# Later places in the front for SyncE's loads and VectorE's first transposes

### What does this kernel compute?

```python
xn = _layernorm(x)
# attention
x = xn @ W_qkv + b_qkv                        # 4096 tokens x 768
x = x.reshape(Bv, HEADS, Sv, -1)              # a head takes whole tokens: 64 tokens make its 1024 rows of 48
q, k, v = jnp.split(x, 3, axis=-1)            # 16 columns each
qk = jnp.einsum('bhse,bhte->bhst', q, k) * scale
attn = jax.nn.softmax(qk + mask, axis=-1)     # causal
sa = jnp.einsum('bhst,bhte->bhse', attn, v).reshape(Bv, Sv, -1)
attention = sa @ W_out + b_out
# feed-forward
s = jnp.einsum('bnd,d->bn', xn, routing_token)
...                                           # light for all tokens, heavy for 256 of each batch entry
out = x_in + attention + feed_forward
```

### What was edited?

In the list of SyncE, the loads of queries and keys of blocks 1 to 3 move from tiles 10, 14 and 20 to 13, 17 and 22; the loads of values from 26 and 27 to 27 and 29; the light weights from 16 to 18; the stores of the pieces of blocks 1 and 2 from 17 and 23 to 19 and 24, and their loads by two or three tiles (part 1 of block 1 from 21 to 23); the store and the load of the maxima of block 0 by one tile each. On VectorE the transposes of blocks 1 and 2 move from tiles 13 and 18 to 16 and 20; ScalarE's first piece follows two tiles behind each (`P_AT`). Block 0 keeps its places. No transfer and no arithmetic is added or dropped.

```diff
-    T_AT = {5: 0, 13: 1, 18: 2}
+    T_AT = {5: 0, 16: 1, 20: 2}
     P_AT = {t + 2: f for t, f in T_AT.items()}
...
             for t in range(NT):
                 store_qkv(t)
-                if t in (2, 10, 14, 20):
-                    load_qk((2, 10, 14, 20).index(t))
-                elif t in (26, 27):
-                    load_v((26, 27).index(t))
-                elif t == 16:
+                if t in (2, 13, 17, 22):
+                    load_qk((2, 13, 17, 22).index(t))
+                elif t in (27, 29):
+                    load_v((27, 29).index(t))
+                elif t == 18:
                     load_light()
-                elif t in (6, 17, 23):
-                    store_pieces((6, 17, 23).index(t))
+                elif t in (6, 19, 24):
+                    store_pieces((6, 19, 24).index(t))
                 elif t == 8:
                     load_pieces(0, 0)
                     load_pieces(0, 1)
-                elif t in (19, 24):
-                    load_pieces((19, 24).index(t) + 1, 0)
-                elif t in (21, 25):
-                    load_pieces((21, 25).index(t) + 1, 1)
-                elif t == FIRST_DONE + 3:
+                elif t in (21, 26):
+                    load_pieces((21, 26).index(t) + 1, 0)
+                elif t in (23, 28):
+                    load_pieces((23, 28).index(t) + 1, 1)
+                elif t == FIRST_DONE + 4:
                     store_m(0)
-                elif t == FIRST_DONE + 4:
+                elif t == FIRST_DONE + 5:
                     load_m(0)
```

### What does the profiler show before the change?

How to read it: one execution, slowest core, us unless ns; L and a number is a source line. 1 busy time by engine, 2 the same in 40 slices (tenths; PEclk the granted TensorE clock), 3 DMA queues, 4 the chain that set the end, 5 groups by cost and what they waited for, 6 DMA issues and landing times. The chain is left out here.

```text
span 705.6 us, 12334 instructions
## 1 busy us (share of the span) xinstructions
PE 660.3 (94%) x3923; PEld 291.7 (41%) x3923; DVE 563.1 (80%) x1587; ACT 392.4 (56%) x876; POOL 380.6 (54%) x774
## 2 busy tenths in 40 slices
PE   4995999899999999989999999999999999999995
PEld 2552555333333333323323333333333434678675
DVE  4853888899999999999999999999999595563211
ACT  2331322387877777728858868777776565230210
POOL 4663550358858657657886755554543274431603
PEclk9997999899999999979999999999999999999999
DMA  8675999769786676795999648458484261956512
GB/s 274 195 183 159 230 237 235 173 134 153 136 140 138 90 139 103 97 145 94 164 152 150 122 87 120 74 54 118 79 159 35 42 123 34 207 107 163 106 60 30
DMA packets 259776, 92.48 MB, mean 131 GB/s; under 512 B 229808, under 2 KB 245328, under 8 KB 256592
## 3 DMA queue, kind: packets, MB, share of 16 engines
q1 hardware_dynamic: 258176, 89.60, 65.9%
q0 software_dynamic: 1536, 2.10, 1.7%
HBM read 56.65 MB, written 35.01 MB: 130 GB/s over the span
## 5 line engine op out<-in xcount | busy, mean ns | idle before, releaser
L1268 DVE CUSTOM_DVE_ANT_0 ps<-ps,maskrow 128x640 f32<-128x640 f32 (+7 forms) x512 | 375.3, 779 | 27.6 <-PE ps L1034 26.0
L904 ACT ACTIVATE strips<-ps 128x512 f32<-128x512 f32 (+1 forms) x608 | 313.0, 577 | 111.0 <-PE ps L1076 88.7
L1034 PE MATMUL ps<-QTk,QTq 96*128 96x512 bf16 (+3 forms) x768 | 190.5, 337 | 22.6 <-DVE mx L1268 15.4
L1076 PE MATMUL ps<-QTq,QTk 99*128 99x512 bf16 (+3 forms) x768 | 185.4, 331 | 1.5 <-DMA QTq<-m_d 0.6
L1094 PE MATMUL ps<-strips,vext 128*32 128x512 f32 (+3 forms) x1536 | 162.0, 497 | 0.9 <-DVE oT L1291 0.4
L1034 PEld LDWEIGHTS ps<-QTk,QTq 96*128 96x128 bf16 x768 | 53.7, 98 | 170.9 <-DVE mx L1268 137.2
L1076 PEld LDWEIGHTS ps<-QTq,QTk 99*128 99x128 bf16 x768 | 68.4, 98 | 88.3 <-ACT strips L904 40.2
L1747 POOL TENSOR_SCALAR_AFFINE_SELECT strips<-strips 128x512 f32<-128x512 f32 x128 | 79.4, 636 | 41.6 <-ACT strips L904 41.2
L994 PE MATMUL ps<-shared,xrT 128*128 128x384 f32 (+1 forms) x256 | 94.9, 503 | 0.1
L1268 DVE DVE_READ_ACCUMULATOR2_ANT mx<- 128x1 f32 x512 | 72.3, 141 | 0.0
L1640 POOL TENSOR_TENSOR r<-qkT,pieces 128x1024 f32<-128x1024 f32 x16 | 34.1, 2132 | 50.2 <-ACT pieces L883 41.9
(11 more groups left out here) (154 smaller groups left out, 668.3 us busy)
## 6 DMA issues: line engine op xcount, KB each, us to landing
pieces_d<-pieces SPq DMA_DIRECT2D x64, 192.0 KB, 3.5
qk<-qkv_d SPq DMA_DIRECT2D x64, 128.0 KB, 3.9
qkv_d<-shared SPq DMA_DIRECT2D x16, 384.0 KB, 4.0
QTq<-pieces_d SPq DMA_DIRECT2D x16, 384.0 KB, 5.1
QTk<-pieces_d SPq DMA_DIRECT2D x16, 384.0 KB, 7.6
QTq<-pieces_d SPq DMA_DIRECT2D x16, 256.0 KB, 5.7
QTk<-pieces_d SPq DMA_DIRECT2D x16, 256.0 KB, 8.3
vext<-qkv_d SPq DMA_DIRECT2D x16, 256.0 KB, 5.8
```

The source lines that it names most:

```text
L904: nc.scalar.activation(dst, src, ACT.Exp, scale=SCALE).then_inc(exp_done, 1)
L1034: mm = pe.matmul(psM[:, s, at:at + n], QTq[0:W, f % 3, c * 1024 + qb * P:c * 1024 + (qb + 1) * P], QTk[0:W, f % 3, c * 1024 + k0:c * 1024 ...
L1076: mm = pe.matmul(psE[:, (NE * q + j) % ES, k * n:(k + 1) * n], QTk[0:W + 3, q % 3, c * 1024 + kb * P:c * 1024 + (kb + 1) * P], QTq[0:W + 3 ...
L1268: ins = nc.vector.tensor_tensor_reduce(scores, scores, maskrow[:, 1024 - n:1024], 1.0, MASKED, ALU.add, ALU.max, mx[:, f % 2, 8 * c + qb:8 ...
```

### How long did it take before?

| | |
|---|---|
| time, median of 3 runs | 706.35 us (704.91 to 706.52) |
| the profiled execution: span | 705.6 us |
| TensorE (PE) busy | 660.3 us, 94% |
| VectorE (DVE) busy | 563.1 us, 80% |
| ScalarE (ACT) busy | 392.4 us, 56% |
| GpSimd (POOL) busy | 380.6 us, 54% |
| hardware DMA queue, share of 16 engines | 65.9% |

### What was predicted before the run?

The prediction took TensorE to bind the front and summed -3.5 + 2.6 + 0.5 + 2.3 to about +1.9 us, giving 708.2 us, range 702.8 to 712.5.

### Faster or slower?

Change in run time: +0.93%.

| | before | after |
|---|---|---|
| time, median of 4 runs | 706.43 us (704.91 to 707.99) | 713.30 us (713.09 to 715.85) |
| the profiled execution: span | 705.6 us | 714.1 us |
| VectorE's idle time ahead of its row maxima, all of the run | 27.6 us | 39.1 us |
| TensorE's idle time ahead of the scores, all of the run | 1.5 us | 6.1 us |

The ratio after to before is 1.0093, with a 95% interval from 1.0068 to 1.0118: about 6.6 us slower. The instructions are the same 12334. The profiled execution of the kernel after is the longest of its four runs (715.85 us, the others 713.09 to 713.44), so what its rows add up to can lie some 2 us above the timed loss.

A forecast was written before the change was run, and what follows sets the result against it.

The forecast's parts named there:

- The first wait for pieces stays.: TensorE's front: the 4.09 us wait for the first pieces stays, as the first transpose, its store and its load keep their places.
- The second wait of 4.59 us, for VectorE, goes, and tile 15 comes earlier.: Front: VectorE's first row maximum can come 4.0 us earlier, the transpose costs about 0.5; gain at tiles 15 to 25 about 3.5.
- Pieces of block 1 come late for tile 26, by 2.6 us.: Tile 26: pieces go out near 100 and land near 107.3, TensorE asks near 104.7; a wait of about 2.6 us.
- The clock costs 0.5 us behind that wait.: TensorE behind the wait at tile 26: perhaps 0.5 us more for the clock.
- The maxima land 2.3 us late.: Before the first scores: block 0's maxima, stored one tile later, land some 2.3 us later, reckoned from the last eviction.
- The main loop carries the shift to the end.: Main loop: it keeps TensorE full, so the summed shift of about +1.9 us is carried to the end.

### Why was the prediction wrong?

The main cause: the change wins 4.3 us early in the front, but puts two transfers that TensorE needs at fixed points, block 1's pieces and block 0's maxima, behind other transfers in SyncE's queue, and both land too late. TensorE stands 5.58 us for the pieces, loses 2.2 us more at half its clock, and gets the maxima 3.9 us later than before. Behind the two places stands where the loads went: out of a stretch (62 to 78 us) in which the DMA engines were already half idle (their share fell from 0.50 to 0.33) into one (78 to 100 us) in which they are full (0.99 before, 1.01 after). What shows it: with SyncE's list as before and VectorE's second transpose alone moved from tile 13 to 15 (ScalarE's first piece following it), the kernel took 701.47 us, 0.9926 of before; the changed kernel with its pieces and maxima put earlier again, and the second load of values behind the last tile, took 706.80 us, the time of before; and from there, moving the 1.2 MB of light weights alone into the idle stretch gave 704.08 us.

- **The first wait for pieces stays.** Held: 4.12 us against 4.09.
- **The second wait of 4.59 us, for VectorE, goes, and tile 15 comes earlier.** Held: TensorE no longer waits there. Tile 15 came 4.0 us earlier and tile 25 4.3 us; the prediction carried 3.5, as it set 0.5 us aside for the transpose in its new place, which do not show.
- **Pieces of block 1 come late for tile 26, by 2.6 us.** This is the step that failed most: the mechanism was right, but TensorE waited 5.58 us. The prediction took the pieces' issue from the time at which tile 23 is evicted. VectorE was done with it at 99.3, as forecast; but SyncE was still issuing the load of block 3's queries and keys, which took 5.46 us from 95.94, so the pieces went out at 102.30 instead of near 100. That load had set their issue in the kernel before too: there it took 4.45 us from 93.22, and the store of tile 21, evicted at 96.1, and then the pieces went out only behind it, at 97.72 and 98.72. Their time to landing was much as before (5.5 to 6.1 us for the three parts, 5.4 to 6.3 before). The rest is that TensorE asked at 104.1, not 104.7.
- **The clock costs 0.5 us behind that wait.** It cost more. After the 5.58 us of standing the granted clock was 0.50, that is 1.2 GHz, from 109.60 to 113.10 us: four products took 2.87 us where they take 1.45 us at the full 2.4 GHz, and tile 27 started 5.7 us after tile 26 instead of 3.5. That is 2.2 us. No row stood behind the 0.5, and even a wait of 2.27 us, in the kernel with pieces and maxima put earlier again, had 5.1 us between these two tiles, 1.7 us more than before. The Trainium skill ("TensorE: Matmul & The Clock Gate", in "Part 1: The HAM clock gate") says that the gate knows only half and full rate; the two times of these products agree.
- **The maxima land 2.3 us late.** They came 3.9 us late: from the first unit behind the last tile to the first scores 7.2 us passed instead of 3.3. The prediction counted the one tile, and took the queue for free. The store of tile 30, ahead of the maxima, took 4.02 us to issue behind the load of block 2's pieces and the second load of values. With those values put behind the last tile the wait fell from 4.38 to 2.35 us, and with the maxima one tile earlier besides, to 1.08 us; there the stores of the maxima, 6 KB each, took 5.1 us to land instead of 1.8. The Trainium skill ("DMA: Bandwidth & Descriptors", in "Queues, rings and completion order") says that each DMA engine takes its descriptors in the order of its ring; the 5.1 us behind a load of 768 KB and a store of 384 KB agree with that.
- **The main loop carries the shift to the end.** Held: 7.6 us at the first scores, 7.9 and 8.5 us at the first and last transposes of the attention's outputs, and about 6.6 us by the ratio of the timed runs (the profiled execution is the longest of its four).

With the measured terms the sum of the prediction reads -4.3 + 5.6 + 2.2 + 3.9 = +7.4 us at the first scores, where +1.9 was forecast. The terms were all named and each cost was too small: the two late transfers were timed as if SyncE's queue and the DMA engines were free when their turn came, and the price of the lower clock was a guess.

Repairing the two late places does not by itself keep the gain. With the pieces alone put earlier the kernel took 709.57 us and the wait for the maxima grew to 5.59 us; with the maxima one tile earlier and the second load of values behind the last tile as well, it took 706.80 us, ratio 0.9989 (0.9970 to 1.0008), and waits of 2.27 and 2.26 us stayed. The rival, that the transfers' total work fixes the end of the front, explains those two runs, but not the 701.47 us with the same transfers in their old places, nor the share of 0.34 to which the DMA engines fall from 110 to 120 us in the changed kernel.

What stays open: how the wait for the maxima splits between their later place and the transfers ahead of them. The kernels with only the values put aside (711.45 us) and with the maxima earlier besides (710.94 us) have overlapping intervals. Open is also whether a load in the wrong stretch costs through the full DMA engines or through the time that its issue holds up SyncE's queue. Both are seen. With the pieces' second load moved up by two tiles its parts took 7.9 to 8.8 us to land instead of 5.5 to 6.1. But when the light weights were then moved away, these landing times and the share from 78 to 100 us (0.92 against 0.94) stayed, and only the issue came earlier, by 2.45 us for the pieces' store and 3.74 us for their load.

### What carries over to other kernels?

When a wait of a compute engine is mended by moving its own instruction, leave the transfers where they are, or move them earlier: here one transpose moved by two tiles gave 0.9926 of the time, and the same idea with two transposes and the loads moved along gave 1.0093. Read the DMA share stretch by stretch before placing a load, since time left idle in one stretch is missing in the next. For a transfer with a deadline, count what stands ahead of it in the queue, with the issue times measured in a crowded stretch.

### What did the runs show of the hardware that was not expected?

The time to issue a transfer was not fixed; it grew with what had been issued just ahead. The four loads of one block's queries and keys took 2.80 us to issue at 77.84 in the kernel after, at the end of the half-idle stretch; 5.46 us at 95.94, behind one load of pieces of 768 KB; and 8.54 us at 99.06 in the kernel with pieces and maxima put earlier again, behind two such loads. A store of one tile took 0.33 us to issue, or 4.02. Moving a small store out of such a jam saved only a part of the time: 6 KB took 1.8 us to land where they were issued late, and 5.1 us where they were issued early behind a large load.
